# Weights ahead of a context in two halves, and five norms that centre on TensorE and scale last

### Which function is being tuned?

```python
def _layernorm(x, axis=-1, eps=1e-05):
    m = jnp.mean(x, axis=axis, keepdims=True)
    v = jnp.var(x, axis=axis, keepdims=True)
    return (x - m) / jnp.sqrt(v + eps)
...
    def _L0_xattn_ref(k, v, q, Wk, Wv, bv, Wq, bq, Wo, bo):
        kp = jnp.einsum('bsd,ed->bse', k, Wk)
        vp = jnp.einsum('bsd,ed->bse', v, Wv) + bv
        qp = jnp.einsum('bsd,ed->bse', q, Wq) + bq
        scale = 1.0 / jnp.sqrt(jnp.float32(kp.shape[-1]))
        scores = jnp.einsum('bqd,bkd->bqk', qp, kp) * scale
        probs = jax.nn.softmax(scores, axis=-1)
        ctx = jnp.einsum('bqk,bkd->bqd', probs, vp)
        return jnp.einsum('bqd,ed->bqe', ctx, Wo) + bo
...
        # in _L2_attn_ref
        def layer_normalize(p):
            mean = jnp.mean(p, axis=-1, keepdims=True)
            st_dev = jnp.sqrt(jnp.mean((p - mean) ** 2, axis=-1, keepdims=True))
            return (p - mean) / st_dev
        ...
            att_block = layer_normalize(att_out + x)
            ff = (att_block @ W1.T + b1) @ W2.T + b2
            return layer_normalize(ff + att_block)
...
    x = x + _L0_xattn_ref(ctx_1024, ctx_1024, _layernorm(x, axis=-1), L0_xattn_Wk, ...)
    x = x + _L0_attn_ref(_layernorm(x, axis=-1), ...)
    x = x + _L0_ffn_ref(_layernorm(x, axis=-1), ...)
    x = x + _L1_xattn_ref(_layernorm(x, axis=-1), ctx_1024, mask_BxS2_bk1, ...)
    x = x + _L1_attn_ref(_layernorm(x, axis=-1), ...)
    x = x + _L1_ffn_ref(_layernorm(x, axis=-1), ...)
    x = x + _L2_xattn_ref(_layernorm(x, axis=-1), ctx_1024, fside_Bx16xSxS2_0, ...)
    x = x + _L2_attn_ref(_layernorm(x, axis=-1), ...)
    ...
```

### What was edited?

The second weights are transferred ahead of the context, and the context in two halves with a signal each. TensorE computes the scores of a half and then the value products of that half, and turns the probabilities ahead of the bias and last-key products. Five norms no longer write a normalized tile for TensorE to turn. TensorE multiplies the raw values by the identity, adds a product of the broadcast mean with a negated identity (`NEG`), which leaves the turned centred values in PSUM. In four of them (ahead of the L1 attention, the L1 feed-forward, the L2 cross-attention and the L2 attention's `W12`) ScalarE copies these out, TensorE spreads the inverse root over the same bank, and VectorE multiplies the two; in the fifth (ahead of the L0 attention) the inverse root is applied behind the projections. The lookups stand between the mean's product and the root's product. ScalarE keeps the raw values once the statistics have read them. `W12` gets the identity added. Two mask operations move behind the L1 cross-attention's norm, and two `keep_clock` counts shrink.

```diff
-        ... "x0": 5, ... "att": 8, ...
+        ... "x0": 2, ... "att": 4, ...
...
+        NEG = sb("NEG", [P, P])
...
-            sp.dma_start(CT[:, :, :], d["ctxT"]).then_inc(sig["ctxT_landed"], 16)
             a, n = SPANS["group_second"]
             sp.dma_start(W[:, a:a + n], d["wpack"][:, a:a + n]).then_inc(sig["second_landed"], 16)
+            for half in range(2):
+                sp.dma_start(CT[:, 2 * half:2 * half + 2, :], d["ctxT"][:, 2 * half:2 * half + 2, :])\
+                    .then_inc(sig[f"ctxT_landed{half}"], 16)
...
+            pool.tensor_scalar(NEG[:, :], ident, -1.0, None, ALU.mult).then_inc(sig["zeroed"], 1)
...
+            def turn_centred(src, xn, bank, place, spare, meanwhile=None):
+
+                pe.matmul(PS[:, bank, 0:P], src, ident, start=True, stop=False, skip_group_check=True)
+                pe.wait_ge(*due("mean"))
+                pe.matmul(PS[:, bank, 0:P], MV[:, xn, 0:1].broadcast_to([P, P]), NEG[:, :], start=False, stop=True,
+                          skip_group_check=True).then_inc(sig["centre"], 1)
+                if meanwhile:
+                    meanwhile()
+                keep_clock(spare, place)
+                pe.wait_ge(*due("centre_taken"))
+                pe.wait_ge(*due("root"))
+                pe.matmul(PS[:, bank, 0:P], RS[:, xn:xn + 1].broadcast_to([P, P]), ident, start=True, stop=True)\
+                    .then_inc(sig["turned"], 1)
...
-            pe.wait_ge(sig["ctxT_landed"], 16)
-            pe.wait_ge(sig["l0x_prep_taken"], 2)
-            projected_values(0)
-            pe.wait_ge(sig["l0x_qp"], 1)
-            for b in range(B):
-                m = pe.matmul(PS[32 * b:32 * b + 32, 5, 0:KEYS], XT[:, T_QP % T_RING, 32 * b:32 * b + 32], CT[:, b, :],
-                              start=True, stop=True)
-            m.then_inc(sig["l0x_scores"], 1)
-            projected_values(1)
-            projected_values(2)
-            projected_values(3)
+            for half in range(2):
+                pe.wait_ge(sig[f"ctxT_landed{half}"], 16)
+                pe.wait_ge(sig["l0x_qp"], 1)
+                for b in (2 * half, 2 * half + 1):
+                    m = pe.matmul(PS[32 * b:32 * b + 32, 5, 0:KEYS], XT[:, T_QP % T_RING, 32 * b:32 * b + 32], CT[:, b, :],
+                                  start=True, stop=True)
+                if half:
+                    m.then_inc(sig["l0x_scores"], 1)
+                pe.wait_ge(sig["l0x_prep_taken"], 2)
+                projected_values(2 * half)
+                projected_values(2 * half + 1)
+            pe.wait_ge(sig["l0x_exp"], 1)
+            for c in range(CH):
+                m = pe.transpose(PS[:, 6, P * c:P * c + P], L0P[:, P * c:P * c + P], ident)
+            m.then_inc(sig["l0x_pt"], 1)
...
-            keep_clock(1, "l0x_s")
-            pe.wait_ge(sig["l0x_exp"], 1)
-            for c in range(CH):
-                m = pe.transpose(PS[:, 6, P * c:P * c + P], L0P[:, P * c:P * c + P], ident)
-            m.then_inc(sig["l0x_pt"], 1)
...
-            turn(XN[:, N_L0A % N_RING, :], 0)
+            pe.wait_ge(*due("x_ready"))
+            pe.wait_ge(sig["zeroed"], 5)
+            pe.matmul(PS[:, 0, 0:P], X[:, X_L0X, :], ident, start=True, stop=False, skip_group_check=True)
+            pe.wait_ge(*due("mean"))
+            pe.matmul(PS[:, 0, 0:P], MV[:, N_L0A, 0:1].broadcast_to([P, P]), NEG[:, :], start=False, stop=True,
+                      skip_group_check=True).then_inc(sig["turned"], 1)
...
-                    pe.wait_ge(sig["onehot_landed"], 32)
-                    for j in range(8):
-                        m = pe.matmul(PS[:, 2, H * j:H * j + H], HOT[:, 4 * j:4 * j + 4, :].rearrange("p q k -> p (q k)"),
-                                      RELB[:, :], start=True, stop=True)
-                    m.then_inc(sig["bt_mm"], 1)
-                keep_clock(1, ("l1a", "l3a")[i])
-                turn(XN[:, xn % N_RING, :], 1)
+                    def lookups():
+                        pe.wait_ge(sig["onehot_landed"], 32)
+                        for j in range(8):
+                            m = pe.matmul(PS[:, 2, H * j:H * j + H],
+                                          HOT[:, 4 * j:4 * j + 4, :].rearrange("p q k -> p (q k)"),
+                                          RELB[:, :], start=True, stop=True)
+                        m.then_inc(sig["bt_mm"], 1)
+                if i == 0:
+                    pe.wait_ge(sig["x_kept"], 2)
+                    turn_centred(X[:, X_L1X, :], xn, 1, "l1a", 2, lookups)
+                else:
+                    keep_clock(1, "l3a")
+                    turn(XN[:, xn % N_RING, :], 1)
...
-            last_key_and_value(0, 5)
-            keep_clock(2, "l1f")
-            turn(XN[:, N_L1F % N_RING, :], 1)
+            pe.wait_ge(sig["x_kept"], 3)
+            turn_centred(X[:, X_L1A, :], N_L1F, 1, "l1f", 2, lambda: last_key_and_value(0, 5))
...
-                keep_clock(2, ("x0", "x1")[i])
-                turn(XN[:, xn % N_RING, :], 1)
+                if i == 0:
+                    pe.wait_ge(*due("x_ready"))
+                    turn_centred(X[:, X_L1A, :], xn, 1, "x0", 2)
+                else:
+                    keep_clock(2, "x1")
+                    turn(XN[:, xn % N_RING, :], 1)
...
-            cross(0, N_L2X, T_L2X, "l2x_q", lambda: carry(0, XN[:, N_L2X % N_RING, :]))
+            cross(0, N_L2X, T_L2X, "l2x_q", lambda: carry(0, XT[:, T_L2X % T_RING, :], True))
...
-            pe.matmul(PS[:, 4, 0:P], w("l2a_w1"), w("l2a_w2"), start=True, stop=True).then_inc(sig["w12"], 1)
+            pe.matmul(PS[:, 4, 0:P], w("l2a_w1"), w("l2a_w2"), start=True, stop=False, skip_group_check=True)
+            add(4, ident, ident).then_inc(sig["w12"], 1)
...
-            keep_clock(4, "att")
-            turn(XN[:, N_ATT % N_RING, :], 1)
-            add(0, ident, XN[:, N_ATT % N_RING, :], False)
+            pe.wait_ge(sig["x_kept"], 5)
+            turn_centred(X[:, X_ATT, :], N_ATT, 1, "att", 4)
...
+            def take_centred(xn, bank):
+
+                act.wait_ge(*due("centre"))
+                act.copy(XN[:, xn % N_RING, :], PS[:, bank, 0:P]).then_inc(sig["centre_taken"], 1)
...
+                elif x != X_OUT:
+                    act.wait_ge(*due("read"))
...
+            keep(X_L1X, 0)
+            take_centred(N_L1A, 1)
             keys_and_values(0, 3, 3)
             act.wait_ge(sig["bt_mm"], 1)
             act.copy(BTF[:, :], PS[:, 2, 0:P]).then_inc(sig["bt_taken"], 1)
-            keep(X_L1X, 0)
...
             self_attention(0)
+            keep(X_L1A, 0)
+            take_centred(N_L1F, 1)
             keys_and_values(1, 0, 6)
             last_key_and_value(0, 5)
-            keep(X_L1A, 0)
...
             keys_and_values(1, 1, 4)
+            take_centred(N_L2X, 1)
             keys_and_values(1, 2, 5)
...
+            def centred(xn, xt, bank, eps=LN_EPS):
+
+                dve.bn_aggr(MV[:, xn, :], ST[:, xn, :]).then_inc(sig["mean"], 1)
+                dve.wait_ge(*due("mean"))
+                root_seed(xn, eps)
+                newton(xn, 0)
+                newton(xn, 1, "root")
+                dve.wait_ge(*due("turned"))
+                tt(XT[:, xt % T_RING, :], XN[:, xn % N_RING, :], PS[:, bank, 0:P], ALU.mult).then_inc(sig["xnt"], 1)
+
+            def projected_centred(bank, xn, xt, to, eps=LN_EPS):
+
+                dve.wait_ge(*due("proj"))
+                dve.bn_stats(ST[:, xn, :], PS[:, bank, 0:P]).then_inc(sig["read"], 1)
+                dve.wait_ge(*due("read"))
+                centred(xn, xt, to, eps)
...
-            norm(X[:, X_L0X, :], N_L0A)
+            statistics(X[:, X_L0X, :], N_L0A)
+            dve.bn_aggr(MV[:, N_L0A, :], ST[:, N_L0A, :]).then_inc(sig["mean"], 1)
+            dve.wait_ge(*due("mean"))
+            root_seed(N_L0A, LN_EPS)
+            newton(N_L0A, 0)
             turned(T_L0A, 0)
+            newton(N_L0A, 1)
...
+            norm(X[:, X_L0A, :], N_L1X)
+            turned(T_L1X, 0)
             dve.wait_ge(sig["mask_landed"], 48)
             dve.tensor_scalar(HI[:, :, :], MK[:, :, :], 10.0, -5.0, ALU.mult, ALU.add).then_inc(sig["dve_ran"], 1)
             dve.tensor_scalar(HIL[:, :], MKL[:, :], 10.0, -5.0, ALU.mult, ALU.add).then_inc(sig["dve_ran"], 1)
             dve.wait_ge(*due("dve_ran", 2))
-            norm(X[:, X_L0A, :], N_L1X)
-            turned(T_L1X, 0)
...
-            projected(0, N_L1F)
-            turned(T_L1F, 1)
+            projected_centred(0, N_L1F, T_L1F, 1)
...
-            projected(3, N_ATT, 0.0)
-            turned(T_ATT, 1)
+            projected_centred(3, N_ATT, T_ATT, 1, 0.0)
```

More of the change, by code:

```diff
@@ L103 @@
     bt_mm bt_taken bt_ready
-    l2a_xt l2a_q l2a_k l2a_v l2a_q4 l2a_k4 l2a_kb_a l2a_kb_d l2a_vbd l2a_scores l2a_shift l2a_exp l2a_pt l2a_u l2a_ub l2a_tok
+    l2a_xt l2a_q l2a_k l2a_v l2a_q4 l2a_k4 l2a_kb_a l2a_kb_d l2a_vbd l2a_scores l2a_shift l2a_exp l2a_pt l2a_u l2a_tok
     l2a_ot l2a_ott w12 w12_taken
@@ L311, in _ @@
```

(73 more changed lines are left out.)

17 lines of the change are left out of this document (8 added, 9 removed).

### What did one profiled run look like?

One profiled execution on the slowest core, in us unless ns is written; L12 is line 12 of the kernel. 1 busy time (PEld: TensorE's weight loads), 2 busy tenths in 40 slices (PEclk: granted clock), 3 DMA queues, 4 the chain that ended last, 5 costly groups with the idle time before them and its releaser, 6 DMA issues.

```text
span 240.8 us, 4531 instructions; the slowest of 8 cores (233.7 to 240.8 us)
## 1 busy us (share of the span) xinstructions
PE 204.1 (85%) x1759; PEld 173.2 (72%) x1759; DVE 138.9 (58%) x493; ACT 90.1 (37%) x254; POOL 24.5 (10%) x52
## 2 busy tenths in 40 slices
PE   7586589979999986798987987859999897987775
PEld 7374479968678974796766746749889895776554
DVE  5136654554652156577776678674556566777840
ACT  2025342333343124544851523007347363740322
POOL 4400100000000016004030000000000003140210
PEclk9679857999999999589999999997999999999987
DMA  5999997000001992000000000000000000000000
GB/s 103 262 302 347 327 344 266 4 1 0 3 0 46 311 407 104 0 3 0 0 3 0 4 0 3 0 0 0 3 1 3 1 0 0 3 0 3 0 4 11
DMA packets 3553, 17.27 MB, mean 72 GB/s; under 512 B 536, under 2 KB 1320, under 8 KB 2380
## 3 DMA queue, kind: packets, MB, share of 16 engines
q1 hardware_dynamic: 3292, 16.38, 20.9%
q0 software_dynamic: 240, 0.60, 0.8%
HBM read 16.91 MB, written 0.07 MB: 70 GB/s over the span
## 4 chain that ended last, share of the span: by engine, by line
PE 66%; DVE 24%; issue 4%; DMA 3%; ACT 1%; SPq 1%; DVEq 0%
PE PS L987 7%; PE PS L426 5%; PE PS L825 5%; PE PS L994 5%; PE PS L553 4%; DMA W<-in_wpack 3%; PE PS L834 3%; PE PS L594 2%; DVE NR L1320 2%; PE PS L607 2%; PE PS L843 2%; PE PS L414 2%; PE PS L422 2%; DVE XN L1338 2%; PE PS L409 2%
## 5 line engine op out<-in xcount | busy, mean ns | idle before, releaser
L1070 ACT ACTIVATE FH<-PS,W 128x128 f32<-128x128 f32 x76 | 21.3, 379 | 31.2 <-PE PS L987 29.7
L409 PE MATMUL PS<-W 128*128 128x128 f32 x186 | 23.9, 279 | 0.0
L409 PEld LDWEIGHTS PS<-W 128*128 128x128 f32 x186 | 21.9, 192 | 1.0 <-issue 0.8
L825 PE MATMUL PS<-KT,ARENA 128*128 128x257 f32 x64 | 16.2, 384 | 1.3 <-DVE ARENA L1646 1.3
L987 PE MATMUL PS<-XT,EARLY 128*128 128x128 f32 x128 | 17.2, 292 | 0.0
L987 PEld LDWEIGHTS PS<-XT,EARLY 128*128 128x128 f32 x128 | 16.2, 204 | 0.0
L1070 ACT ACTIVATE ARENA<-PS 128x256 f32<-128x256 f32 (+2 forms) x19 | 8.5, 467 | 20.5 <-PE PS L510 9.6
L371 POOL TENSOR_TENSOR ARENA<-ARENA,W 128x512 f32<-128x512 f32 x6 | 6.1, 1046 | 93.9 <-ACT ARENA L1070 77.7
L414 PE MATMUL PS<-W,XN 128*128 128x128 f32 x15 | 5.2, 347 | 12.2 <-DVE XN L1338 9.4
L1070 ACT ACTIVATE ARENA<-ARENA 128x512 f32<-128x512 f32 (+1 forms) x14 | 8.0, 569 | 17.2 <-DVE ARENA L1512 9.3
L994 PE MATMUL PS<-EARLY,FH 128*128 128x128 f32 x104 | 13.8, 281 | 0.0
(11 more groups left out here) (305 smaller groups left out, 425.9 us busy)
## 6 DMA issues: line engine op xcount, KB each, us to landing
EARLY<-in_l0f_w SPq DMA_DIRECT2D x3, 1152.0 KB, 18.0
EARLY<-in_fside SPq DMA_DIRECT2D x1, 2056.0 KB, 10.7
EARLY<-in_l1x_w SPq DMA_DIRECT2D x2, 1024.0 KB, 17.6
EARLY<-in_l2f_w SPq DMA_DIRECT2D x1, 2048.0 KB, 16.0
W<-in_wpack SPq DMA_DIRECT2D x1, 1106.0 KB, 29.8
L1FW<-in_l1f_w SPq DMA_DIRECT2D x1, 1024.0 KB, 26.7
W<-in_wpack SPq DMA_DIRECT2D x1, 598.0 KB, 7.0
RB<-in_wrows POOLq DMA_DIRECT2D x1, 576.0 KB, 12.1
```

Source lines behind the costliest of these rows:

```text
L409: pe.matmul(PS[:, bank, 0:P], operand, operand, start=True, stop=True)
L825: pe.matmul(PS[:, g, 0:KEYS], QB[:, b, P * g:P * g + P], KT[:, i, b, :], start=True, stop=True)\
L1070: return act.activation(o, i, fn, **k)
```

### What were the times without the change?

| | |
|---|---|
| time, median of 3 | 242.84 us (241.69 to 242.84) |
| profiled execution, its own time | 242.74 us |
| its span on the slowest core (core 2) | 240.8 us |
| spans of the other cores | 233.7 to 239.4 us |
| busy share of the span: PE, DVE, ACT, POOL | 85%, 58%, 37%, 10% |
| chain that ended last: PE, DVE, issue, DMA | 66%, 24%, 4%, 3% |
| mean granted TensorE clock of core 2 | 0.935 |

### Faster or slower?

New time over old: 0.9836, so faster.

The changed kernel takes 238.67 us (median, 238.26 to 239.39) against 242.74 us for the kernel before on the same chip. The ratio is 0.9836, 95% interval 0.98 to 0.9872: about 4.1 us faster. The profiled execution took 238.26 us; its longest span is 236.3 us, on core 4.

The account below looks back on a forecast made before the run. The prediction took a chain of small steps waiting for each other, not any engine's throughput, to set the time where the change acts. Its terms, -3.7 - 0.4 - 1.25 + 0.45 - 0.3 = -5.2, gave 237.6 us, range 235.2 to 239.8.

Parts of the forecast that it names:

- The start: First cross-attention: second weights queued ahead of the context let output products start near 13.0 instead of 16.74, gaining 3.7 us.
- The L0 attention's norm: First changed norm: shortened too, but TensorE still has two key-and-value groups ahead of it; gain 0.4 us.
- The L2 cross-attention's: Norm ahead of the second cross-attention: loses subtract-and-scale and its hop, gains products and a ScalarE copy; net gain 0.15 us.
- The L1 feed-forward's and the attention block's norms: Both lose subtract-and-scale (0.41) and its hop, gain products and a ScalarE copy; net gains 0.6 and 0.5 us.
- The lookups behind the mean's product: L1 attention: lookups (1.95) already held the turn; centring ahead and scale's product behind make it slower by about 0.45 us.
- The mask operations: Two mask operations leave the chain, gaining some 0.3 us by estimate.
- The strongest way to the other side: Late context half and low clock cancel the start's gain; four hand-overs cost half a microsecond each: 244.5 us; slower 0.04.

### Why was the prediction right, and where its steps missed?

Forecast were 237.6 us, by a sum of −5.2; measured were 238.67, which is −4.1. The direction and the main term were right; three terms among the norms were mis-sized, and one loss was not foreseen.

**The start: −3.7 forecast, −3.9 measured, and the main cause of the outcome.** The forecast was that the second weights, queued ahead of the context, would be used near 6.5, that the scores would be complete near 10.3 and that the output products would start near 13.0 instead of 16.74. In the trace it is 6.37, 10.40 and 12.58. With the new start alone the kernel took 239.25 us against 243.19 (3.9 us, or 4.3 by the ratio). The Trainium skill says ("DMA: Bandwidth & Descriptors", "Queues, rings and completion order") that each DMA engine takes the descriptors of a ring in the ring's order; the trace agrees, as the same weights were used at 9.01 behind the context and at 6.37 ahead of it.

**But more than half of that is TensorE's clock.** The forecast added up waits and orders and named the clock only as a danger. In the kernel before, TensorE stands idle 2.56 us for the second weights, and its granted clock is 0.50 from 10 to 14 us: scores 1.09 us, twelve value products 2.85. With nine unused products in that wait, and the weights no earlier, the clock stayed at 1.00, the scores took 0.64 and the value products 1.60, and the kernel 240.99 us: 2.2 of the 3.9 us (by the ratios, 2.5 of 4.3). The other 1.7 (3.9 − 2.2) are left for the earlier weights and the new order; the split is by this one order of the two steps. The kernel before has the same contrast within one profile: two of its cores ran the scores in 0.64, and from the first norm to the second they took 11.31 and 11.91 us; the six that ran them in 1.08 or 1.09 took 12.66 to 15.20. (On one of the six, core 0, the rows show a granted clock of 1.00 all the same; the cores are parted here by the times of their products.) That the forecast of the start came out so near is in part luck, as it had no term for the clock. The Trainium skill ("TensorE: Matmul & The Clock Gate", "What's actually happening") gives the clock two levels, 1.2 and 2.4 GHz, of which the low one is the default and activity brings the high one; the granted 0.50 and 1.00, and scores of 1.09 against 0.64, agree.

**The context's halves: no term of their own, and none measured.** With the context in one transfer behind the second weights the ratio to the kernel before was 0.9836, the same as with halves. With it, three cores waited 0.8 to 1.2 us for the context and fell to the low clock (12.2 to 12.6 us from the first norm to the second, at most 11.15 in the changed kernel). These three were the longest of that profile (237.0 to 237.3 us), so that a small gain of the halves is not excluded; both intervals reach from 0.98 to 0.9872, about 0.9 us to either side. Computing the scores by halves has a price of its own: the two halves take 1.26 us, while all of them in one go took 0.64 at the same clock. Both kernels compared here pay it; the second weights ahead of a whole context with whole scores was not tried.

The terms that follow are read from stretches, each from the statistics of one norm to those of the next, at full clock where the clock varies.

**The L0 attention's norm: −0.4 forecast, −0.45 measured** (7.57 to 7.12). **The L2 cross-attention's: −0.15 forecast, −0.16 measured** (21.61 to 21.45).

**The L1 feed-forward's and the attention block's norms: −0.6 and −0.5 forecast, −0.24 and −0.20 measured.** The failed step was to count the dropped subtract-and-scale (0.41) and its hop as gain, and to set too little against it. Core 1, VectorE, ahead of the attention block, in the kernel before:

```profile
148.04 0.21 DVE L1323 TENSOR_SCALAR RS<-NR 128x1 f32<-128x1 f32 x1
148.29 0.41 DVE L1338 TENSOR_SCALAR XN<-PS,MV,RS 128x128 f32<-128x128 f32 x1
149.19 0.29 DVE L1348 COPY XT<-PS 128x128 f32<-128x128 f32 x1 [0.49 <-PE PS L414]
```

and in the changed kernel:

```profile
145.60 0.21 DVE L1374 TENSOR_SCALAR RS<-NR 128x1 f32<-128x1 f32 x1
146.55 0.29 DVE L1348 TENSOR_TENSOR XT<-XN,PS 128x128 f32<-128x128 f32 x1 [0.74 <-PE PS L431]
```

From the root's start to the last operation's start it is 1.15 before and 0.95 after. A hand-over to TensorE and back is left, and it became longer: VectorE's wait for it rose from 0.49 to 0.74. In the chains of waits of core 1 the root's product (two instructions, ahead of the L1 feed-forward) takes 0.47 where the turn (one instruction) took 0.34, and it starts 0.14 after its input where the turn started 0.04 after; together that is 0.23 of the 0.25. Of 0.41 and a gap of 0.04 that leaves 0.20 (0.45 − 0.25). The L1 feed-forward's stretch at full clock went from 9.54 to 9.30, as seen with one redundant VectorE operation at the beginning of the list, which takes away the delay told below.

**The lookups behind the mean's product: +0.45 forecast, +0.59 measured** (shortest stretch 11.03 to 11.62 or 11.63). The reason was right: the lookups, not the norm, held this place. The start of the lookups moved from 0.53 to 0.99 us behind the start of the last key-and-value products ahead of them (84.54 to 85.07; 79.17 to 80.16), by the centring; and from their end, as the next product starts, to the first use of the turned tile it is 0.94 instead of 0.78 (82.04 to 82.98; 86.96 to 87.74). That makes 0.46 + 0.16 = 0.62. With this norm put back (and two unused products fewer ahead of the L2 attention) the stretch was 11.02 and 11.03 again on the two cores whose clock didn't fall. On the others it was 11.11 to 12.00, so the 0.59 is a price at full clock, and no run shows that the slowest core pays it.

**What no step foresaw: VectorE starts twice some 0.4 us late, +0.39 and +0.35.** In the changed kernel the multiplication ahead of the L1 feed-forward starts 0.42 us after its wait is over, and a copy in the L2 attention 0.40 us, where 0.04 is usual. The latter makes most of the L2 attention's +0.43 (15.09 to 15.52), in code of which the forecast took no change; the former takes back more than the feed-forward's norm gained. With one redundant VectorE operation at the beginning of the list, and nothing else changed, both are gone (9.69 to 9.30, 15.52 to 15.17). So the two delays hang on the places of operations in VectorE's list and not on the norms' work. What in the chip makes them is open. One row bears on it: on all eight cores of the changed kernel an 8 KB packet of the instruction queue q14 starts behind each delayed operation (on core 1 by 0.64 and 0.67 us), and with the redundant operation it starts ahead of them (on core 1 by 2.15 and 3.56), where nothing is late. So the loading of instructions is a candidate; no run tests it. The 0.08 left in the L2 attention (15.17 against 15.09) went only where two unused products fewer stood ahead of it; that run changed more than this, so its cause is not separated.

**The mask operations: −0.3 forecast, −0.28 measured.** From the last update of `x` to the next norm's statistics it is 0.66 or 0.67 us in the kernel before and 0.38 or 0.39 in the changed kernel, on all eight cores. Core 5, VectorE, before:

```profile
44.04 0.35 DVE L1392 SCALAR_TENSOR_TENSOR X<-PS,SM,X 128x128 f32<-128x128 f32 x1 [0.55 <-PE PS L562]
44.42 0.17 DVE L1498 TENSOR_SCALAR HI<-MK 128x12 f32<-128x12 int32 x1
44.51 0.16 DVE L1499 TENSOR_SCALAR HIL<-MKL 128x2 f32<-128x2 int32 x1
44.70 0.29 DVE L1303 BATCH_NORM_STATS2 ST<-X 128x6 f32<-128x128 f32 x1
```

and in the changed kernel:

```profile
42.90 0.35 DVE L1460 SCALAR_TENSOR_TENSOR X<-PS,SM,X 128x128 f32<-128x128 f32 x1 [0.66 <-PE PS L585]
43.28 0.29 DVE L1351 BATCH_NORM_STATS2 ST<-X 128x6 f32<-128x128 f32 x1
```

The length of the whole stretch depends on how long the clock is low in it, and comes in steps; the steps of 17.22 and 18.81 in the kernel before have counterparts 0.28 lower, 16.94 with the context in one transfer and 18.53 with the L1 norm put back. The changed kernel's own profile has neither, as the granted clock was 0.81 at the stretch's end, on all eight cores from 40 to 44 us; on cores 4 to 7 it was 0.81 to 0.86 until 54, and the L1 cross-attention got up to 1.1 us longer there (33.66 to 34.75). No other profile shows this, not even with nearly the same change, so it is not put down to the change.

**The sum.** −3.9 (start) − 0.45 − 0.24 − 0.16 − 0.20 + 0.59 + 0.39 + 0.43 − 0.28 (masks) = −3.8, beside the measured −4.1. The start's term is a difference of times of the slowest core and the others are differences at full clock, so this is a rough account. With the old start and the rest of the change (norms, lookups and mask operations) the kernel took 242.15 us against 243.19; the ratio, 0.9967, makes it a gain of 0.8 us with bounds of 0.1 and 1.5. The terms of this part at full clock sum to +0.1. So what it gave would have to come from stretches that vary with the granted clock, such as the L1 feed-forward's (median 10.71 before, 9.70 in that run); this is inferred and not shown, and why fewer cores fell to the low clock there was not tested.

The strongest way to the other side, that the start would give nothing because a half of the context lands late and the clock stays low, did not come about in the changed kernel's profile: on all eight cores the second half's scores ran behind the value products of the first with no wait ahead of them, and each half took 0.63, its time at full clock. It can happen on a core: in the profile with the L1 attention's norm put back, whose start is the changed kernel's, the half scores of core 7 took 1.07, and its first stretch 13.70.

### What carries over to other kernels?

Read the granted clock behind every long wait of TensorE: here the slower products behind a wait of 2.56 us cost more (2.2 us) than a new order of the transfers and products won besides (1.7 us), and nine unused products alone bought the larger part. When an operation is taken out between two hand-overs, price the hand-over that stays: dropping 0.41 us of VectorE's work gave 0.20, as the product in its place was longer and started later. And where a stretch that the change hardly touches gets longer by some 0.4 us on every core alike, look for an issue piece in the chain (time in which the engine waits for nothing that the profile shows) before naming the change as its cause: here moving VectorE's list by one operation took it away. A profile's clock row is worth a look too before its stretches are compared: a granted clock of 0.81 on every core made one profile's stretches longer, and no other's.

### What did the runs show of the hardware?

VectorE can start an operation about 0.4 us (0.40 and 0.42) after its wait is over, at the same two places on all eight cores, in each of three profiles (the changed kernel, with the old start, and with the context in one transfer); one 128x1 memset more at the beginning of its list took both delays away. A wait of TensorE of 1.17 us for the context was followed by half scores of 1.07 us where 0.63 is the time at full clock, though the weights' product ahead of that wait had run in 0.49. The scores of the four batches took 0.64 us in one go and 1.26 in two halves at the same clock. The granted clock was 0.81 on all eight cores at once in one profile (40 to 44 us), between the two levels of 0.50 and 1.00. And on two cores the clock's row shows 1.00 where the scores took their time at the low clock (1.08 on core 0 of the kernel before, 1.07 for a half on core 7 with the L1 attention's norm put back).
